# Decoder layer on 8 cores: the order of the ramp (values first, norm by row tile, second key tile later)

### What is the reference?

```python
x = x + attn(layernorm(x), Wq, Wk, Wv, Wo)              # causal, RoPE on q and k, 32 query heads, 8 key heads of 32
x = x + xattn(layernorm(x), ctx, Wq, bq, Wk, bk, Wv, bv, Wo, bo)
x = x + ffn(layernorm(x), weight, weight_scale)         # inputs quantised to fp8 in blocks of 128

# attention of the first layer, x: [8, 256, 1024]
q = x @ Wq; k = x @ Wk; v = x @ Wv                      # 1024x1024, 1024x256, 1024x256
q, k = rope(q), rope(k)
out = softmax(mask(q @ k.T / sqrt(32))) @ v
return out @ Wo
```

### What does the change do?

The first half of the value weights (V0.0) becomes the first chunk, and its products for both row tiles are made first (`early_values`), in two banks of their own, from where VectorE copies them to `v_early`; the second half's result is added to them later. The norm of x has its own variance, guess and normalisation for each row tile. V0.0 and K0.0 are split to low parts in halves of 512 columns. Of the keys only K0.0 is projected in the ramp; K0.1 is projected in slots 7 and 9 of `timeline(0)`, behind the first query tile, and picked apart (`copied_keys`) at slot 17. The first heads' maxima wait for the copies of K0.0 alone. The warm-up ahead of the transposes has 36 products instead of 84, and another of 20 (16 before) now stands between the transposes of the two row tiles.

```diff
--- before.py
+++ after.py
@@ -38,7 +38,7 @@
 
 
 K_CHUNKS, V_CHUNKS, O_CHUNKS = KV // P, KV // P, KT
-CHUNK_NAMES = ([f"K0.{i}" for i in range(K_CHUNKS)] + ["Q0.0", "V0.0", "Q0.1", "V0.1"]
+CHUNK_NAMES = (["V0.0", "K0.0", "Q0.0", "K0.1", "Q0.1", "V0.1"]
                + [f"Q0.{i}" for i in range(2, UNITS)] + [f"O0.{i}" for i in range(O_CHUNKS)]
                + [f"K1.{i}" for i in range(K_CHUNKS)] + ["V1.0", "Q1.0", "Q1.1", "V1.1"]
                + [f"Q1.{i}" for i in range(2, UNITS)] + [f"O1.{i}" for i in range(O_CHUNKS)]
@@ -80,10 +80,10 @@
 ACC = 8
 HEAD_BANKS, OUT_BANKS, WARM_BANK = (0, 1, 2, 3), (6, 7), 6
 USE_BANK = ([(f"x{i}", i) for i in range(2 * TT)]
-            + [("rows", 4), ("K0.0", 4), ("K0.1", 5), ("V0.0", 6), ("V0.1", 7)]
+            + [("rows", 4), ("early0", 6), ("early1", 7), ("K0.0", 4), ("K0.1", 6), ("V0.0", 6), ("V0.1", 7)]
             + [(f"K0.{i} {g}", g) for i in range(K_CHUNKS) for g in range(G)]
-            + [(f"Q0.{u}", 4 + u % 2) for u in range(UNITS)]
-            + [("O0.0", 4), ("O0.1", 5), ("O0.2", 0), ("O0.3", 1)]
+            + [(f"Q0.{u}", 5 - u % 2) for u in range(UNITS)]
+            + [("O0.0", 5), ("O0.1", 4), ("O0.2", 0), ("O0.3", 1)]
             + [("h0", 4), ("h1", 5), ("K1.0", 2), ("K1.1", 3), ("V1.0", 6), ("V1.1", 7), ("h2", 0), ("h3", 1)]
             + [(f"K1.{i} {g}", g) for i in range(K_CHUNKS) for g in range(G)]
             + [(f"Q1.{u}", 4 + u % 2) for u in range(UNITS)]
@@ -93,11 +93,11 @@
 TURN = {n: len([m for m, b in USE_BANK[:i] if b == BANK[n]]) for i, (n, _) in enumerate(USE_BANK)}
 
 
-TILE_NAMES = (["K0.0", "K0.1"] + [f"Q0.{u}" for u in range(UNITS)]
+TILE_NAMES = (["K0.0", "Q0.0", "K0.1"] + [f"Q0.{u}" for u in range(1, UNITS)]
               + ["K1.0", "K1.1"] + [f"Q1.{u}" for u in range(UNITS)])
 TILE = {n: t for t, n in enumerate(TILE_NAMES)}
 
-KEYS_AT = [{6: "K0.0", 10: "K0.1"}, {0: "K1.0", 3: "K1.1"}]
+KEYS_AT = [{7: "K0.0", 17: "K0.1"}, {0: "K1.0", 3: "K1.1"}]
 
 PRODUCTS = ((0, 0), (0, 1), (1, 0))
 
@@ -122,7 +122,9 @@
                  out=OUT_AT_CAUSAL),
          Offsets(high=8, low=9, maxes=12, turn=15, scores=23, exps=25, pv=29, den=1, refine=4, high2=5, low2=6,
                  out=OUT_AT)]
-VALUE_STEPS = [{(7, 0): range(0, 4), (11, 0): range(4, 8), (15, 0): range(8, 10), (16, 1): range(10, 12),
+SECOND_KEYS = {7: range(0, 4), 9: range(4, 8)}
+SECOND_KEYS_ROTATE, SECOND_KEYS_HIGH, SECOND_KEYS_LOW = 10, 11, 12
+VALUE_STEPS = [{(15, 0): range(8, 10), (16, 1): range(10, 12),
                 (19, 0): range(12, 14), (23, 0): range(14, 16)},
                {(15, 0): range(8, 11), (16, 1): range(11, 13), (23, 0): range(13, 16)}]
 VALUES_AT = 25
@@ -130,12 +132,12 @@
 CONSTS = 12
 PHASES = {"x": 0, "h": 1, "y": 2}
 
-NORMS = [("x", range(TT))] + [(phase, range(tt, tt + 1)) for phase in "hy" for tt in range(TT)]
-NORM = {"x": 0, "h": 1, "y": 1 + TT}
+NORMS = [(phase, range(tt, tt + 1)) for phase in "xhy" for tt in range(TT)]
+NORM = {"x": 0, "h": TT, "y": 2 * TT}
 H0_AT, H1_AT = 5, 2
 SECOND_HALF_AT = [0, 2]
 
-WARM_UP = {"before x": 84, "x": 16, "before y": 0, "y": 16}
+WARM_UP = {"before x": 36, "x": 20, "before y": 0, "y": 16}
 
 
 def slot_task(sl, offset, length=1, step=1):
@@ -180,6 +182,7 @@
         k_raw = before_rounding("k_raw", [P, 2, D])
         keys = sb("keys", [P, NKV, 2, T], FP32R)
         v_sb = sb("v_sb", [P, TT, KV], FP32)
+        v_early = sb("v_early", [P, TT, KV], FP32)
         part = [sb(f"part{i}", [P, 2, T], FP32R) for i in range(PARTS)]
         rope_c = sb("rope_c", [P, T], FP32)
         rope_s = sb("rope_s", [P, T], FP32)
@@ -263,6 +266,8 @@
         raw_in = {p: sem(f"raw_in_{p}") for p in PLACES}
         hi_split = {p: sem(f"hi_split_{p}") for p in PLACES}
         lo_split = {p: sem(f"lo_split_{p}") for p in PLACES}
+        first_lo = sem("first_lo")
+        early_kept = sem("early_kept")
         chunk_begun = sem("chunk_begun")
         f_scaled = sem("f_scaled")
         ctx_hi = sem("ctx_hi")
@@ -362,6 +367,13 @@
             engine.wait_ge(hi_split[PLACE[c]], LOADS[c])
             tensor_tensor(lo, raw_place(c), hi.bitcast(FP32), ALU.subtract).then_inc(lo_split[PLACE[c]], 1)
 
+        def split_lo_by_halves(engine, tensor_tensor, c):
+
+            hi, lo = place(c)
+            engine.wait_ge(hi_split[PLACE[c]], LOADS[c])
+            for cols, done in ((slice(0, HALF), first_lo), (slice(HALF, D), lo_split[PLACE[c]])):
+                tensor_tensor(lo[:, cols], raw_place(c)[:, cols], hi[:, cols].bitcast(FP32), ALU.subtract).then_inc(done, 1)
+
         block = stack.enter_context(nc.Block())
 
         @block.sync
@@ -397,7 +409,7 @@
                 for half in range(2):
                     cols = slice(half * HALF, (half + 1) * HALF)
                     sp.dma_start(xres[:, tt, cols], x[tt, :, cols]).then_inc(x_in[2 * tt + half], 16)
-            load_up_to(CHUNK["K0.1"])
+            load_up_to(CHUNK["K0.0"])
             for dst, src in ((cos_sb, cos_t), (sin_sb, sin_t)):
                 sp.dma_start(dst[:, :], src).then_inc(rope_in, 16)
             load_up_to(CTX_AFTER)
@@ -472,7 +484,9 @@
                     .then_inc(quantised[1], 1)
 
             pool.wait_ge(xn_ready, TT)
-            for c in range(CHUNK["O0.3"]):
+            for name in ("V0.0", "K0.0"):
+                split_lo_by_halves(pool, nc.gpsimd.tensor_tensor, CHUNK[name])
+            for c in range(CHUNK["Q0.0"], CHUNK["O0.3"]):
                 split(c)
             split_context()
             for c in range(CHUNK["O0.3"], CHUNK["Q1.2"]):
@@ -544,6 +558,8 @@
                                                  scale=SCALE).then_inc(exp_done, 1)
                     if (k := slot_task(sl, at.high)) is not None:
                         tile_high(f"Q{attn}.{k[0]}")
+                    if attn == 0 and sl == SECOND_KEYS_HIGH:
+                        tile_high("K0.1")
                     if sl - 1 in KEYS_AT[attn]:
                         copy_keys(act, scalar_copy, KEYS_AT[attn][sl - 1], keys_act, (0, 1))
                     if (k := late_task(sl, at.den)) is not None:
@@ -564,20 +580,21 @@
             for row, src in ((0, bq2), (D // P, bk2)):
                 rows = src.rearrange("(c p) -> c p", p=P)
                 act.dma_start(bias_rows[row:row + rows.shape[0], :], rows).then_inc(bias_in, 16)
-            rsqrt_guess(0)
-            for c in range(K_CHUNKS):
-                split_hi(act, scalar_copy, c)
             for tt in range(TT):
-                for half in range(2):
-                    transposed_high("x", tt, half, ht)
+                rsqrt_guess(NORM["x"] + tt)
+            transposed_high("x", 0, 0, ht)
+            split_hi(act, scalar_copy, CHUNK["V0.0"])
+            transposed_high("x", 0, 1, ht)
+            transposed_high("x", 1, 0, ht)
+            split_hi(act, scalar_copy, CHUNK["K0.0"])
+            transposed_high("x", 1, 1, ht)
             wait_full(act, "rows")
             nc.scalar.activation(bias_sb[:, :], bank("rows")[:, 0:BIAS_ROWS], ACT.Copy).then_inc(bias_ready, 1)
             act.wait_ge(bias_ready, 1)
             act.sem_inc(acc_out[BANK["rows"]], 1)
-            for c in range(K_CHUNKS, HI_FIRST):
+            for c in range(CHUNK["Q0.0"], HI_FIRST):
                 split_hi(act, scalar_copy, c)
-            for i in range(K_CHUNKS):
-                tile_high(f"K0.{i}")
+            tile_high("K0.0")
             timeline(0)
             rsqrt_guess(NORM["h"])
             split_hi(act, scalar_copy, CHUNK["V1.0"])
@@ -692,7 +709,8 @@
 
                 at_least(dve, pv_done, attn * UNITS)
                 if attn == 0:
-                    copied = nc.vector.tensor_copy(v_sb[:, tt, :], bank(use)[:, 0:KV])
+                    dve.wait_ge(early_kept, TT)
+                    copied = nc.vector.tensor_tensor(v_sb[:, tt, :], bank(use)[:, 0:KV], v_early[:, tt, :], ALU.add)
                 else:
                     dve.wait_ge(const_in, CONST_DMAS * 16)
                     copied = nc.vector.tensor_tensor(v_sb[:, tt, :], bank(use)[:, 0:KV], bv_sb[:, :], ALU.add)
@@ -776,6 +794,10 @@
                         tile_rotate(f"Q{attn}.{k[0]}")
                     if (k := slot_task(sl, at.low)) is not None:
                         tile_low(f"Q{attn}.{k[0]}")
+                    if causal and sl == SECOND_KEYS_ROTATE:
+                        tile_rotate("K0.1")
+                    if causal and sl == SECOND_KEYS_LOW:
+                        tile_low("K0.1")
                     if sl - 1 in KEYS_AT[attn]:
                         copy_keys(dve, nc.vector.tensor_copy, KEYS_AT[attn][sl - 1], keys_dve, (2, 3))
                     if (k := late_task(sl, at.refine)) is not None:
@@ -800,15 +822,20 @@
             cleared.then_inc(ones_row, 1)
             for tt in range(TT):
                 statistics(tt, coming_in=True)
-            variance(0)
-            normalise(0)
+                variance(NORM["x"] + tt)
+                normalise(NORM["x"] + tt)
```

(71 more changed lines are left out.)

### What did one profiled run look like?

The page is one execution under the profiler, slowest core; times in us unless marked ns, Lnnn a source line. Parts: engine busy times, 40 slices in busy tenths (PEclk is TensorE's granted clock), DMA queues, the critical chain, the costliest instruction groups (busy, mean ns, idle before and its releaser), DMA issues.

```text
span 249.0 us, 6130 instructions; the slowest of 8 cores (248.2 to 249.0 us)
## 1 busy us (share of the span) xinstructions
PE 233.6 (94%) x2597; PEld 194.9 (78%) x2597; DVE 143.9 (58%) x291; ACT 113.7 (46%) x180; POOL 150.7 (61%) x82
## 2 busy tenths in 40 slices
PE   1989999999999989999999999999999999989994
PEld 1879988888889867678999887778876767868783
DVE  3546755568776771363734466666675237999332
ACT  2383522554665634415258546777664752010000
POOL 5089773257699633005269999888896995050500
PEclk9999999999999999999999999999999999999999
DMA  5999819851122200019960578122225020000022
GB/s 125 330 332 332 278 40 221 266 180 47 43 87 84 87 4 3 0 53 292 308 193 3 163 207 243 69 84 88 84 70 189 4 83 0 3 0 0 0 87 84
DMA packets 9119, 29.66 MB, mean 119 GB/s; under 512 B 1146, under 2 KB 1540, under 8 KB 9092
## 3 DMA queue, kind: packets, MB, share of 16 engines
q1 hardware_dynamic: 8496, 28.22, 37.4%
q10 hardware_dynamic: 596, 1.05, 1.1%
HBM read 28.22 MB, written 1.05 MB: 118 GB/s over the span
## 4 chain that ended last, share of the span: by engine, by line
PE 71%; DVE 12%; POOL 6%; DMA 5%; issue 3%; ACT 2%; SPq 0%; DVEq 0%; ACTq 0%
PE acc L846 13%; PE acc L847 11%; PE acc L848 11%; PE acc L1022 8%; PE heads L962 6%; PE heads L1007 5%; PE heads L848 3%; PE heads L847 3%; PE heads L846 3%; DMA xres<-in_x 3%; DVE mx L773 3%; DMA w_raw<-in_chunks 2%; POOL w_lo L363 2%; PE heads L936 1%; PE acc L976 1%
## 5 line engine op out<-in xcount | busy, mean ns | idle before, releaser
L363 POOL TENSOR_TENSOR w_lo<-w_raw,w_hi 128x1024 fp32r<-128x1024 f32 x43 | 102.1, 2394 | 61.5 <-ACT w_hi L503 53.7
L503 ACT ACTIVATE w_hi<-w_raw 128x1024 fp32r<-128x1024 f32 x43 | 44.5, 1058 | 4.4 <-POOL w_raw L453 3.0
L846 PE MATMUL acc<-ht_hi,w_hi 128*128 128x256 f32 x144 | 43.3, 301 | 1.1 <-DVE ht_lo L661 1.1
L773 DVE TENSOR_REDUCE mx<-heads 128x4 fp32r<-128x1024 f32 (+1 forms) x32 | 33.5, 1088 | 15.7 <-PE heads L962 9.3
L847 PE MATMUL acc<-ht_hi,w_lo 128*128 128x256 f32 x144 | 40.6, 282 | 0.0
L848 PE MATMUL acc<-ht_lo,w_hi 128*128 128x256 f32 x144 | 40.6, 282 | 0.0
L846 PEld LDWEIGHTS acc<-ht_hi,w_hi 128*128 128x128 f32 x144 | 27.3, 190 | 5.6 <-issue 4.4
L847 PEld LDWEIGHTS acc<-ht_hi,w_lo 128*128 128x128 f32 x144 | 27.5, 191 | 0.2
L848 PEld LDWEIGHTS acc<-ht_lo,w_hi 128*128 128x128 f32 x144 | 27.4, 190 | 0.0
L543 ACT ACTIVATE probs_a<-heads 128x1024 f32<-128x1024 f32 (+1 forms) x16 | 13.8, 917 | 17.6 <-PE heads L1013 13.0
L543 ACT ACTIVATE probs_b<-heads 128x1024 f32<-128x1024 f32 (+1 forms) x16 | 13.8, 916 | 11.1 <-PE heads L1013 7.6
(11 more groups left out here) (213 smaller groups left out, 482.7 us busy)
## 6 DMA issues: line engine op xcount, KB each, us to landing
w_raw<-in_chunks SPq DMA_DIRECT2D x43, 512.0 KB, 5.9
xres<-in_x SPq DMA_DIRECT2D x4, 256.0 KB, 4.9
c_raw_lo<-in_ctx SPq DMA_DIRECT2D x2, 512.0 KB, 9.2
out_x<-xres ACTq DMA_DIRECT2D x4, 256.0 KB, 2.4
bo_sb<-in_bo SPq DMA_DIRECT2D x1, 512.0 KB, 7.9
c_raw_hi<-in_chunks SPq DMA_DIRECT2D x1, 512.0 KB, 8.5
c_raw_lo<-in_chunks SPq DMA_DIRECT2D x1, 512.0 KB, 9.3
h_raw_hi<-in_chunks SPq DMA_DIRECT2D x1, 512.0 KB, 6.7
```

What stands on the lines that cost most here:

```text
L363: tensor_tensor(lo, raw_place(c), hi.bitcast(FP32), ALU.subtract).then_inc(lo_split[PLACE[c]], 1)
L503: return nc.scalar.activation(dst, src, ACT.Copy)
L773: nc.vector.reduce_max(mx[n % 2][:, qt, :].rearrange("p (g d) -> p g d", d=HD)[:, :, 0], by_block_of_heads[:, :, qt, 0:nk], AX.X).then_inc ...
L846: high = nc.tensor.matmul(dst, left[0], right[0], start=first, stop=False)
```

### What were the times without the change?

| | before |
|---|---|
| timed runs | 251.04 and 267.29 us, median 259.16 |
| profiled execution | 250.8 us, span of its slowest core 249.0 us |
| cores | 248.2 to 249.0 us, granted clock 0.998 to 1.000 |
| TensorE busy | 233.6 us, 94% |
| VectorE busy | 143.9 us, 58% |
| ScalarE busy | 113.7 us, 46% |
| GpSimd busy | 150.7 us, 61% |
| DMA | 29.66 MB, mean 119 GB/s |

### What was predicted before the run?

TensorE was taken to bound the kernel, busy for 94% of the span. From 250.8 us, 2.9 us came off for the earlier queries and 0.3 us was added for K0.1's work: 248.2 us, between 246.3 and 251.2.

### Did it help?

The kernel now needs 1.0% less time.

The changed kernel takes 249.06 us in the median of 11 runs (248.32 to 264.77), the kernel before 251.43 us in the median of 10 (250.85 to 267.29). The ratio of the undisturbed runs is 0.9897, 95% interval 0.9878 to 0.9915: 2.6 us faster (1.03% of 251.1 us, between 2.1 and 3.1 us). The prediction was 248.2 us, in a range of 246.3 to 251.2.

The account below looks back on a forecast made before the run.

Parts of the forecast that it names:

- The start of the queries: End of the ramp: the first query tile starts near 19.6 us instead of 22.5, a gain of 2.9 us.
- the first value products: In the ramp, ahead of the first keys: early values run from 13.7 to 16.6 us, then K0.0 to 19.5.
- its third chunk: GpSimd's weight splits in the ramp: Q0.0 is ready near 19.6 us, so the queries start there.
- equally tight: In the ramp up to the queries: GpSimd is as tight as TensorE, Q0.0 near 19.6 us, K0.0 done at 19.5.
- VectorE's work on the second key tile: Behind the first query tile: K0.1's rotation and copies fit between DVE's other work, with 0.3 us allowed.
- the four waits for the row maxima: TensorE's waits behind the ramp: they remain, 1.3 us in all.
- Two idle times missed: TensorE in the ramp: idle about 1.6 us before the second row tile and 1 us behind it.
- the rate of the warm-up: Warm-up products ahead of the transposes: 12 a microsecond at first and 22 later.
- The clock, named as the way to the slower side: TensorE at the low rate in the ramp: 5.8 us more, ending at 254.0; slower by over 2% had chance 0.05.
- the low rate through all of the first 48 products: Early values and K0.0 in the ramp, all at the low clock rate: 5.8 us more.
- a sum from the rows: Ramp chain: second `xn` near 11.9 us, V0.0's split 12.35, then 12.4 plus three times 2.4, queries near 19.6.

### Why was the prediction right?

**The main cause.** TensorE bounds the kernel (94% busy), and the change lets it begin 2.9 us earlier: the first product with weights comes at 13.3 us instead of 16.3 us in the median of the 8 cores. In the slowest core of each kernel 2.8 us of that still stand at the fourth unit's exponentials (66.70 us instead of 69.52) and 2.7 us at the end (span 246.3 us instead of 249.0). The timed gain is 2.6 us, a ratio of 0.9897 (0.9878 to 0.9915).

**The start of the queries.** The prediction had the first value products from 13.7 us, and the first query tile at 19.6 us, as soon as GpSimd has split its third chunk: a gain of 2.9 us there. Measured: 13.53, 19.67 and 2.9 us (22.57 before). That it came so close is in part luck: GpSimd began at 12.20 instead of 12.4 us, and its first two chunks, in halves, took 5.05 instead of 4.8. GpSimd and TensorE were forecast to be equally tight; the chain runs over GpSimd, and TensorE's 48 products would have ended 0.4 us earlier.

**What the later stages take back.** The prediction allowed 0.3 us for VectorE's work on the second key tile, and said that the four waits for the row maxima, 1.3 us, stay. They are 1.3 us, and 0.1 to 0.2 us of the gain went between the queries and the end. The forecast of 248.2 us was added up from the profiled execution of the kernel before, 250.8 us, and the profiled one of the changed kernel took 248.16; the median of the timed runs, 248.7, stands 0.5 us higher.

**Two idle times missed.** The prediction expected TensorE to idle about 1.6 us ahead of the second row tile's transposes and 1 us behind them. It was 0.7 and 0.3 us. It took 12 products a microsecond for the rate of the warm-up, which is too many: a window of one microsecond also counts the products that its edges cut (12 in each of two, 21 in both together). The 36 warm-up products took 3.97 us, 9 a microsecond, and the first transposes started at 9.20 us.

**The clock, named as the way to the slower side.** It did not happen in the changed kernel: 88 cores that could show it all have 0.998 or more. But it is near. With GpSimd's first two chunks split whole, the first value product waits 1.2 to 2.1 us, and in 10 of 20 cores the granted clock falls for a while, to 0.50 (1.2 GHz) from 16 us on in the profiled ones; those have 248.95 us, the ones that keep it 246.5. With only the norm by row tile and the short warm-up put into the kernel before, the start moves by 1.2 us, cores that keep the clock gain 1.35 us (247.6 instead of 248.95 us), and yet the runs are 251.76 and 252.04 us, because 23 of 36 cores lost the clock and have 249.2 us. The Trainium skill, "TensorE: Matmul & The Clock Gate", section "What's actually happening", describes a gate with these two levels, 1.2 and 2.4 GHz, set by how busy TensorE has been; these rows agree (0.50 and 1.00). The prediction priced the low rate through all of the first 48 products at 5.8 us. In these two kernels a fall cost 1.6 us (249.2 against 247.6) and 2.4 us (248.95 against 246.5), a part of which is that x came later in the cores that lost the clock; the clock was back before the first 48 products were through (in the core that was read 0.50 from 16 to 18 us, 0.66 in the next two, then 1.00). With 84 warm-up products in the changed kernel, where some cores lost it twice, it was 4.3 us (252.6 against 248.3).

**What the prediction did not see: the parts need each other.** It reckoned only the sum. Taken apart, by the median span of the cores that keep the clock throughout, and of those that lose it for a while:

| kernel | cores that keep the clock | against 248.95 before | cores that lose it |
|---|---|---|---|
| changed kernel | 246.1 us | -2.85 | none of 88 |
| before, norm by row tile alone | 248.85 us | -0.1 | none of 32 |
| before, norm by row tile and short warm-up | 247.6 us | -1.35 | 23 of 36, 249.2 us |
| changed, GpSimd's splits whole | 246.5 us | -2.45 | 10 of 20, 248.95 us |
| changed, second key tile in the ramp | 248.4 us | -0.55 | 38 of 68, 249.6 us |
| changed, 84 warm-up products | 248.3 us | -0.65 | 17 of 26, 252.6 us |
| changed, norm of both tiles together, long warm-up | 248.2 us | -0.75 | 5 of 88, 252.4 us |

In other executions the kernel before had 248.65 and 248.85 us, so differences of 0.3 us between rows say nothing. The time of a kernel is that of its slowest core, so the last column decides wherever it holds more than a few cores: the kernel with the second key tile in the ramp took 252.09 to 253.12 us, longer than the kernel before.

The norm by row tile does nothing while 84 warm-up products stand ahead of the transposes: the first tile was ready at 7.49 us and its transposes began at 12.31. The values in front need only the first half of the transposed x: their products began at 13.53 us, 1.9 us before the last part of x was split (15.47), and keep TensorE busy where the clock is at risk; the order alone was not put back, so their share is read from the trace and not measured. The second key tile has to move behind the queries, since with the values gone from slots 7 and 11 TensorE would reach the first maxima 2.1 us before VectorE has the keys. With the key order or the long warm-up put back, 2.2 to 2.3 of the 2.85 us are lost in the cores that keep the clock, and all of it and more in the others.

Of the 2.1 us that the last kernel of the table loses, 0.9 to 1.1 us arise in the ramp (first product with weights at 14.4 us instead of 13.3, first exponentials 1.1 us later); the rest are waits of TensorE near 50 us, 0.4 to 2.6 us in 5 of 8 cores.

Open: for these waits near 50 us the profile names no releaser. They stand also in the changed kernel with 84 warm-up products (0.9 to 2.6 us in 4 of 6 cores) and not in the changed kernel or the kernel before; behind the longest of them, 1.5 and 2.6 us in the one kernel and 2.6 us in the other, the clock fell. Why they arise was not tried. Nor was the norm of both tiles together tried with the short warm-up, or the short warm-up alone.

### What carries over to other kernels?

In a ramp, start TensorE with the operand that is complete first, and write down for each engine when its chain releases the next stage: here a sum from the rows (second `xn`, ScalarE's split, three splits on GpSimd) gave the start of the queries within 0.1 us, with two errors of 0.2 us that cancelled. Fillers ahead of real work in an in-order queue have to be shortened together with what they wait for, or the earlier data buys nothing. Products moved out of a slot leave the other engines' work there uncovered: ask which wait they were hiding. And look at every core and not only at the median: one that loses its clock for a few microseconds sets the time.

### What did the runs show of the hardware?

- With the norm by row tile and the short warm-up in the kernel before, the granted clock fell to 0.50 in a core that had waited only 0.8 us and 1.7 us ahead of it, while another core of the same execution, with the same 1.7 us wait and almost none before it, kept 1.00. Such a kernel is fast in some cores and slow in others, and the slowest core is its time.
- The first warm-up products run at the low rate although the granted clock reads 1.00 there: the first 36 took 3.97 us (0.11 us each), the 20 behind the first transposes 1.28 us (0.06 us each). The rate has to be read from durations or from counts over long windows.
- When x arrives differs by core: the first product of the same kernel came between 15.57 and 16.59 us before the change, and between 13.01 and 13.53 us after it.
